# Holding back the loads of a chunk until the weight two chunks ahead of it has landed

## The diff under test

Before SyncE issues the x and weight loads of chunk c (c from 1 to 15), it waits until the weight of chunk c - 2 has landed; for c = 1 and c = 2 that is the weight of chunk 0. Nothing else is touched.

```diff
+
+AHEAD = 2
...
             for c in range(1, CHUNKS):
+                landed = max(0, c - AHEAD)
+                sp.wait_ge(w_landed[landed % RAW], DMA * (landed // RAW + 1))
                 sp.dma_start(x_raw[:, c, :], x_t[c]).then_inc(x_landed[c], DMA)
                 if c >= RAW:
                     sp.wait_ge(lo_done, LO["w", c - RAW])
```

## The program it belongs to

```python
# x (8, 512, 2048); W (2048, 2048); A (32, 16, 2048); Bw (32, 2048, 16); ids (8,)
result = einsum('bsd,od->bso', x, W) + bias
h = einsum('bsd,brd->bsr', x, A[ids])
out = x + result + einsum('bsr,bor->bso', h, Bw[ids])
```

## The kernel as it stood

| what | before |
|---|---|
| time, median of 3 runs | 203.19 us (202.92 to 203.97) |
| profiled execution, its own time | 203.38 us |
| its span, slowest core (all: 198.7 to 201.4) | 201.4 us |
| TensorE busy | 191.6 us (95%) |
| VectorE / ScalarE busy | 65.5 us / 47.0 us |
| chain that ended last | PE 93%, DMA 4% |
| granted TensorE clock in the first slices of 5 us (tenths) | 9, 9, 5, 9, then 9 |
| HBM read / written | 22.16 MB / 4.19 MB |

### Profiler output for the unedited kernel

The page is one execution under the profiler, slowest core; times in us unless marked ns, Lnnn a source line. Parts: engine busy times, 40 slices in busy tenths (PEclk is TensorE's granted clock), DMA queues, the critical chain, the costliest instruction groups (busy, mean ns, idle before and its releaser), DMA issues.

```text
span 201.4 us, 2226 instructions; the slowest of 8 cores (198.7 to 201.4 us)
## 1 busy us (share of the span) xinstructions
PE 191.6 (95%) x832; PEld 158.3 (79%) x832; DVE 65.5 (33%) x76; ACT 47.0 (23%) x55; POOL 12.0 (6%) x27
## 2 busy tenths in 40 slices
PE   6189999999999999999999999999999999999993
PEld 6068888888888888888888888888888888888882
DVE  0267965322633222225562305050504123010101
ACT  3076862223512112223222111222222220000000
POOL 0030002000000000000430101010101001010100
PEclk9959999999999999999999999999999999999998
DMA  3899999994323222320574715324100101010101
GB/s 77 237 334 307 334 327 324 315 315 170 107 105 104 104 104 102 94 102 18 181 282 112 214 48 155 106 97 167 52 0 0 52 3 52 0 52 0 55 0 52
DMA packets 9354, 26.50 MB, mean 132 GB/s; under 512 B 1296, under 2 KB 1952, under 8 KB 9216
## 3 DMA queue, kind: packets, MB, share of 16 engines
q1 hardware_dynamic: 7488, 20.97, 32.4%
q0 software_dynamic: 1424, 5.12, 7.2%
q10 hardware_dynamic: 432, 0.26, 0.4%
HBM read 22.16 MB, written 4.19 MB: 131 GB/s over the span
## 4 chain that ended last, share of the span: by engine, by line
PE 93%; DMA 4%; ACT 0%; SPq 0%; issue 0%; DVE 0%; DVEq 0%; ACTq 0%
PE bank L301 88%; DMA w_raw<-w_early 4%; PE bank L310 2%; PE bank L309 2%; PE bank L313 2%; ACT w_hi L208 0%; DVE stage L234 0%; SPq L159 0%; DVEq L79 0%; SPq L158 0%; DVEq L290 0%; DVEq L289 0%; ACTq L207 0%
## 5 line engine op out<-in xcount | busy, mean ns | idle before, releaser
L301 PE MATMUL bank<-x_hi,w_hi 128*128 128x512 f32 x256 | 86.6, 395 | 5.1 <-ACT w_hi L208 3.6
L301 PE MATMUL bank<-x_lo,w_hi 128*128 128x512 f32 x256 | 86.1, 394 | 0.0
L301 PE MATMUL bank<-x_hi,w_lo 128*128 128x512 f32 x256 | 85.0, 389 | 0.0
L301 PEld LDWEIGHTS bank<-x_hi,w_hi 128*128 128x128 f32 x256 | 48.7, 191 | 15.7 <-issue 5.6
L220 ACT CAST w_hi<-w_raw 128x1024 fp32r<-128x1024 f32 (+1 forms) x33 | 33.0, 1001 | 105.7 <-PE bank L301 100.0
L301 PEld LDWEIGHTS bank<-x_lo,w_hi 128*128 128x128 f32 x256 | 49.0, 192 | 10.4
L301 PEld LDWEIGHTS bank<-x_hi,w_lo 128*128 128x128 f32 x256 | 48.0, 188 | 10.0
L276 DVE TENSOR_TENSOR w_lo<-w_raw,w_hi 128x1024 fp32r<-128x1024 f32 (+1 forms) x33 | 37.8, 1162 | 42.1 <-ACT w_hi L220 42.0
L234 DVE SCALAR_TENSOR_TENSOR stage<-bank,bias_sb,x_raw 128x512 f32<-128x512 f32 (+1 forms) x17 | 11.9, 717 | 77.3 <-PE bank L301 74.3
L193 POOL DMA_DIRECT2D out_t<-stage x15 | 8.2, 545 | 149.5 <-DVE stage L234 148.7
L256 DVE TENSOR_TENSOR x_lo<-x_raw,x_hi 128x512 fp32r<-128x512 f32 x15 | 10.3, 685 | 0.0
(11 more groups left out here) (27 smaller groups left out, 14.6 us busy)
## 6 DMA issues: line engine op xcount, KB each, us to landing
w_raw<-w_late SPq DMA_DIRECT2D x18, 512.0 KB, 4.5
w_raw<-w_early SPq DMA_DIRECT2D x15, 448.0 KB, 11.8
x_raw<-x_t SPq DMA_DIRECT2D x15, 256.0 KB, 12.2
out_t<-stage POOLq DMA_DIRECT2D x15, 256.0 KB, 2.6
w_raw<-w_early SPq DMA_DIRECT2D x1, 384.0 KB, 7.9
x_raw<-x_t ACTq DMA_DIRECT2D x1, 128.0 KB, 2.4
x_raw<-x_t SPq DMA_DIRECT2D x1, 128.0 KB, 4.7
out_t<-stage SPq DMA_DIRECT2D x1, 128.0 KB, 1.7
```

Of the source, the lines that this page charges most:

```text
L301: return pe.matmul(banks[n % BANKS][:], ws[:, i % RING, col * P:(col + 1) * P], xs[:, c, :], start=start, stop=stop)
```

## A guess before measuring

The prediction took TensorE as the bound, after a start hanging on chunk 0's weight. Landing 3.0 us earlier, plus up to 1.5 us if the clock rises sooner, less a short wait, gave 199.9 us, range 198.2 to 201.8 us.

## On the chip

Run time went down by 0.95%.

| what | before | after |
|---|---|---|
| time, median | 203.58 us (202.92 to 204.06, 4 runs) | 201.68 us (201.61 to 201.73, 4 runs) |
| ratio of the times | | 0.9905, 95% interval 0.9884 to 0.9926 |
| profiled execution, its span on the slowest core | 201.4 us (core 0) | 199.8 us (core 4) |
| spans of the eight cores | 198.7 to 201.4 us | 197.9 to 199.8 us |
| granted TensorE clock, eight cores | 0.98 to 1.00 | 0.98 to 1.00 |

The kernel became 0.95% faster, 1.9 us.

The account below looks back on a forecast made before the run.

Parts of the forecast that it names:

- The cause: Start of the kernel: later chunks share the DMA engines with chunk 0's weight; everything before 10.91 us moves the end one for one.
- The landing: Rest of chunk 0's weight: held alone, it should land near 6.9 us instead of 9.86 us, 3.0 us earlier.
- Chunk 0 on TensorE: Chunk 0's matmuls, 7.0 us before, partly at a low clock: starting at 7.9 us, done at 12.4 to 14.9 us.
- the low clock as kept: Chunk 0's matmuls stay as slow as before: nothing waits for chunk 1's weight and the gain is 3.0 us.
- as ending sooner: TensorE's clock rises sooner during chunk 0: up to a further 1.5 us gained, less a short wait.
- The price: Chunk 1's loads start only after chunk 0's weight: weight 1 lands at 11 to 13 us, cast by about 14 us.
- The way to a slower kernel: Chunks 1 to 3 arrive late, TensorE halts, its clock drops: about 205 us; chance of slower 0.05.

## Afterwards

### Why the prediction had the cause right and the size too large

**The cause: right.** The forecast was 199.9 us, 3.3 us faster; measured was 1.9 us, and at 201.68 us the time lies 0.1 us inside the slow end of the forecast's range (201.8 us), so the range holds it only just. The prediction said that chunk 0's weight lands late because later chunks travel beside it, and that everything ahead of TensorE's second start (its first matmul is followed by a pause until the rest of chunk 0's weight is there) moves the end one for one. Both were shown. With the wait ahead of chunk 1 kept alone and no pacing behind it the kernel took 201.48 us against 203.14 us of the kernel before beside it, ratio 0.992, as with the whole change (201.68 us against 203.58, ratio 0.9905); with the pacing alone, chunks 1 and 2 issued at once, it took 203.43 us, ratio 1.0001; with chunk 1 alone let through, 203.15 us, ratio 0.9985 (interval 0.9961 to 1.001). The main cause of the 1.9 us is therefore the wait that holds everything back until chunk 0's weight has landed: the longest transfer of that weight among the eight cores fell from 7.88 to 5.93 us, the mean from 6.70 to 5.48 us. The waits ahead of chunks 3 to 15 by themselves did nothing for the time that could be measured. And from the start of chunk 1 to the end of the span it is 183.5 to 183.6 us on every core before and after, so the rest of the kernel only moves.

**The landing: the step that was mis-sized.** The prediction put the landing at 6.9 us, 3.0 us earlier, by reading off when 0.70 MB had moved in the trace before. The weight landed at 7.1 to 7.9 us, and the gain on the longest was 1.95 us. The step took the rate of the transfer engines as given and only the order as changed. With the rest held back the rate fell too: from 5 to 8 us core 0 moved 121 GB/s in place of 190, its engines 0.33 busy in place of 0.69, and the transfer still took 5.93 us. Much of the capacity that later chunks had taken was of no use to chunk 0's weight. It was also read from one core, the slowest: on four of the eight the transfer took 5.77 to 6.08 us already before, and the change did less there. The change wins by narrowing the spread, 2.1 us between the fastest and the slowest core before, 0.8 us after, and the metric is the slowest core.

What became shorter is the tail of the transfer. The traces hold the moments at which its sixteen parts were counted in its semaphore. On core 0 the eighth came at 7.40 us before and 7.23 us after, the last at 9.86 and 7.91 us; over the eight cores the mean of the eighth moved by 0.4 us (7.19 to 6.80) and that of the last by 1.2 us (8.68 to 7.46).

The Trainium skill, in "DMA: Bandwidth & Descriptors", section "Queues, rings and completion order", says that one transfer is split over up to 16 engines, that each takes the descriptors of its queue in order, and that transfers of one issuing engine need not complete in the order of their issue. The trace agrees in so far as bytes of later chunks moved ahead of the end of chunk 0's: about 1.5 MB had gone by when it landed, where its own chunk holds 0.70 MB. The trace does not name the engines, so which of them came late, and why, was not shown.

**Chunk 0 on TensorE: a third case.** The prediction took the low clock as kept (gain 3.0 us) or as ending sooner (up to 1.5 us more). It did not see that the slow matmuls could last longer. Chunk 0, from the second start to chunk 1, took 7.01 us on the slowest core before and 7.46 us on the slowest after; the mean of the eight cores rose from 6.67 to 6.93 us, which is less than the cores differ among themselves, so that the earlier start itself lengthened it is not shown. On core 4, the slowest after, it ate the whole gain: a start at 8.77 in place of 9.93 us, and chunk 1 at 16.23 in place of 16.27 us, with the granted clock at 0.50 (1.2 of 2.4 GHz) from 8 to 14 us. So the sum from slowest core to slowest core is a start 2.14 us earlier (10.91 to 8.77 us), less 0.45 us of slower matmuls: 1.69 us, and the span fell by 1.6 us. That the pause ahead of chunk 0 has to do with the slow matmuls was shown by 40 idle matmuls ahead of chunk 0 in place of 16, which close the pause: chunk 0 then took 4.8 us on the three cores where nothing else held it up. The pause does not always bring them: with the first wait alone, one core paused for 1.97 us and still took only 4.64 us for chunk 0. The Trainium skill, in "TensorE: Matmul & The Clock Gate", Part 1, says that the number of slow matmuls at a start differs from run to run; the trace agrees as to the cores of one execution, with 6.06 to 7.40 us for the same 20 matmuls on the eight cores before.

**The price: somewhat larger than forecast, and hidden.** The prediction had chunk 1's weight landing at 11 to 13 us, cast by 14 us, and no wait for it while the low clock lasts. It landed at 13.8 us on the slowest core, later than forecast, and was cast by 14.8 us; TensorE came at 16.2 us, so nothing waited. On core 0 it was nearer: cast by 15.06 us, wanted at 15.48 us. Where chunk 0 ran at the full rate (with the 40 idle matmuls), TensorE did wait for chunk 1's weight, 0.8 to 1.3 us on three of the six cores read. The way to a slower kernel, two chunks in flight starving TensorE, did not occur: on none of the eight cores after is there a wait of TensorE for chunk 1 or a later one.

**What stays open.** Why the transfer of 384 KB takes 5 us with nothing behind it and engines a third busy. Moving the 1 KB index load out of its way brought 201.19 us, within the noise of the change. Whether what slows it beside other chunks is their bytes or their sheer number of packets was not tried. Nor was it tried whose chunks these are, for all eight cores always had the same edit. The late landings lie one to a pair of neighbouring cores: before, 7.88 us beside 5.77 (cores 0 and 1), 7.54 beside 5.97, 6.89 beside 6.08 and 7.54 beside 5.94; in the two kernels that let a chunk through, seven of eight such pairs differ by 1.2 to 2.5 us, with the change none by more than 0.7. So a neighbour's later chunks may count as well as a core's own.

### What to carry to other kernels

Where the first real work waits on a kernel's first transfers, try an empty queue behind them: hold the prefetch of later pieces until they have landed, and only until then. Here that was worth 0.95%. Read all cores before sizing it, since the gain on the slowest core is bounded by what the transfer takes alone, not by the bytes that overtook it. And look at the next wait in line: here chunk 1's weight had 1.4 us to spare on the slowest core and 0.4 us on another.

### What the runs showed of the hardware

A transfer issued first was delayed by transfers issued after it: with one chunk of 0.7 MB behind it on each core's queue, chunk 0's weight took up to 7.77 us, with nothing behind it 5.93 us at most. And earlier work on TensorE was not always worth its time: after a pause the matmuls mostly ran at half the rate (0.43 us apart, later 0.23) for a stretch that did not follow their start. On core 4 the start came 1.16 us earlier and chunk 1 only 0.04 us; on core 0 they came 1.95 and 2.44 us earlier. That rate is best read from the distance between matmuls: on core 6 after, the granted clock reads 1.00 from 8 to 14 us while its chunk 0 took 7.35 us, much as on core 4 (7.46 us), which shows 0.50; the trace of core 6 has no record of the clock before 13.96 us.
